# One table's rows of every third tile fetched by SyncE, one row per transfer

**Profiler page.** One profiled execution on the slowest core, in us unless ns is written; L12 is line 12 of the kernel. 1 busy time (PEld: TensorE's weight loads), 2 busy tenths in 40 slices (PEclk: granted clock), 3 DMA queues, 4 the chain that ended last, 5 costly groups with the idle time before them and its releaser, 6 DMA issues.

```text
span 687.6 us, 21713 instructions
## 1 busy us (share of the span) xinstructions
PE 629.0 (91%) x9486; PEld 566.8 (82%) x9486; DVE 480.0 (70%) x1386; ACT 306.1 (45%) x516; POOL 429.1 (62%) x439
## 2 busy tenths in 40 slices
PE   0049898999999999999999999999899999999997
PEld 0039897999999999999999999999899985544447
DVE  5779365757683856667486947557675788979894
ACT  0069353436434643554465346425443553434521
POOL 6777777777777777777777777777774000323360
PEclk9998999999999999999999999999999999999996
DMA  8973444454554545364544544545433058575730
GB/s 282 402 211 38 108 66 110 42 138 68 111 101 78 135 47 139 40 140 70 109 71 50 133 104 77 113 70 112 70 42 55 33 208 327 193 262 221 273 166 3
DMA packets 26082, 86.29 MB, mean 125 GB/s; under 512 B 10081, under 2 KB 10500, under 8 KB 21508
## 3 DMA queue, kind: packets, MB, share of 16 engines
q0 software_dynamic: 13312, 19.20, 25.3%
q1 hardware_dynamic: 12676, 65.72, 24.7%
HBM read 59.45 MB, written 25.43 MB: 123 GB/s over the span
## 4 chain that ended last, share of the span: by engine, by line
PE 70%; POOL 14%; issue 5%; DVE 5%; DMA 4%; ACT 1%; SPq 0%; DVEq 0%; ACTq 0%
PE acc L1218 16%; PE acc L1220 16%; PE acc L1219 16%; POOL nat L444 14%; DMA arena<-w1t 4%; PE yb L1286 4%; PE tp L1241 3%; PE tp L1218 2%; PE tp L1220 2%; PE tp L1219 2%; PE side L1249 1%; DVE mx_w L696 1%; PE side L1248 1%; PE acc L1297 1%; DVE spread L890 1%
## 5 line engine op out<-in xcount | busy, mean ns | idle before, releaser
L444 POOL DMA_INDIRECT nat<-table,index x416 | 395.3, 950 | 129.0 <-issue 126.2
L1218 PE MATMUL acc<-xT_sb,arena 128*128 128x128 f16 x2304 | 405.7, 220 | 7.8 <-DVE xT_sb L766 4.6
L1220 PE MATMUL acc<-xT_sb,arena 128*128 128x128 f16 x2304 | 405.9, 220 | 0.0
L1219 PE MATMUL acc<-xT_sb,arena 128*128 128x128 f16 x2304 | 405.8, 220 | 0.0
L1218 PEld LDWEIGHTS acc<-xT_sb,arena 128*128 128x128 f16 x2304 | 229.4, 100 | 9.7 <-DVE arena L774 5.4
L1219 PEld LDWEIGHTS acc<-xT_sb,arena 128*128 128x128 f16 x2304 | 226.7, 98 | 1.9
L1220 PEld LDWEIGHTS acc<-xT_sb,arena 128*128 128x128 f16 x2304 | 226.8, 98 | 0.0
L500 ACT ACTIVATE arena<-acc,vec_sb,iv_h 128x128 f32<-128x128 f32 x128 | 57.7, 457 | 176.4 <-PE acc L1298 174.6
L836 DVE SCALAR_TENSOR_TENSOR yb<-spread,vec_sb,yb 128x256 f32<-128x256 f32 x304 | 126.3, 480 | 3.1 <-DVE iv_hp L781 1.6
L452 POOL TENSOR_TENSOR arena<-arena 128x512 f16<-128x512 f32 x16 | 26.5, 1658 | 108.9 <-ACT arena L640 108.9
L699 DVE TENSOR_SCALAR bound<-tiny 128x1 f32<-128x1 f32 x38 | 5.9, 156 | 112.2 <-PE tiny L1304 91.1
(11 more groups left out here) (298 smaller groups left out, 886.5 us busy)
## 6 DMA issues: line engine op xcount, KB each, us to landing
x_spill<-nat SPq DMA_DIRECT2D x10, 1176.5 KB, 5.8
arena<-w1t SPq DMA_DIRECT2D x4, 2048.0 KB, 18.9
h_spill<-arena SPq DMA_DIRECT2D x16, 512.0 KB, 3.9
nat<-table,index POOLq DMA_INDIRECT x416, 3.5
arena<-h_spill SPq DMA_DIRECT2D x3, 2048.0 KB, 8.1
xt_spill<-xT_sb SPq DMA_DIRECT2D x4, 1216.0 KB
nat<-xt_spill SPq DMA_DIRECT2D x4, 1216.0 KB, 7.0
w_raw<-x_spill SPq DMA_DIRECT2D x4, 1176.5 KB, 5.5
```

The costliest lines, as they stand in the source:

```text
L444: nc.gpsimd.indirect_dma_start(nat[:, s, f * E:(f + 1) * E], None, table_rows, bass.IndirectOffsetOnAxis(ap=index[:, t, f:f + 1], axis=0), ...
L1218: mm(out, w(0), x(0), start=first, stop=False)
L1219: mm(out, w(0), x(1), start=False, stop=False)
L1220: return mm(out, w(1), x(0), start=False, stop=last)
```

**Old kernel.**

| what | value |
|---|---|
| median of 3 runs | 690.13 us (689.64 to 690.37) |
| profiled execution, its own time | 689.76 us |
| its span in the trace | 687.6 us |
| PE busy | 629.0 us (91%) |
| DVE busy | 480.0 us (70%) |
| POOL busy | 429.1 us (62%) |
| ACT busy | 306.1 us (45%) |
| granted PE clock, mean over the span | 0.982 of full speed |
| DMA, mean over the span | 125 GB/s |
| last indirect transfer issued | at 524.6 us |

**Computes.**

```python
# B = 2048 rows, NT = 26 tables of V = 6250 rows, E = 90, 13 numbers, D = 26 * 90 + 13 = 2353
emb = emb_tables[jnp.arange(NT)[None, :], categorical_input]
x = jnp.concatenate([emb.reshape(emb.shape[0], -1), numerical_input], axis=1)
h = _bn(jax.nn.relu(x @ w1.T + b1), g1, be1)      # 1024 wide
h = _bn(jax.nn.relu(h @ w2.T + b2), g2, be2)      # 512 wide
h = h @ w3.T + b3                                 # 256 wide
xc = x
for i in range(N_CROSS):                          # 3
    s = xc @ cross_alphas[i]
    xc = xc * s[:, None] + cross_bias[i] + xc
z = _bn(jnp.concatenate([xc, h], axis=1), bn_g, bn_b)   # _bn: over the batch
return jax.nn.sigmoid(z @ wf.T + bf)
```

**Change tried.** In tiles 3, 6, 9, 12 and 15 GpSimd issues 25 indirect transfers, and the rows of the 26th table come from SyncE: it loads 16 row numbers at a time into registers, and issues one direct transfer of 360 bytes for each of the 128 rows. The row numbers arrive as one more small input, which VectorE turns into absolute row numbers with five small operations. The tile's consumers wait for one more semaphore. The statistics of layers 2 and 3 share their buffer with the row numbers.

```diff
+    ROW_TILES = range(3, TILES, 3)
+    LOADS = 16
...
         def rest_landed(t):
-            return 16 * (NT - NA) * (t // SLOTS + 1)
+            return sum(16 * (NT - NA - (u in ROW_TILES)) for u in range(t % SLOTS, t + 1, SLOTS))
+
+        def rows_landed(t):
+            return sum(16 * PT for u in range(t % SLOTS, t + 1, SLOTS) if u in ROW_TILES)
...
             sp.dma_start(raw[:, 1:TILES, :], cat[:, 1:TILES, :]).then_inc(s_raw[1], 16)
+            sp.dma_start(row_raw, catl).then_inc(s_raw[1], 16)
             sp.dma_start(vec_sb[:, :], vec).then_inc(s_vec, 16)
...
+            def single_rows(t):
+
+                for i in range(0, PT, LOADS):
+                    _, at_rows = nc.values_load_multi_w_load_instructions(
+                        row_index[t:t + 1, i:i + LOADS], engines=[mybir.EngineType.SP], min_val=(NT - 1) * V,
+                        max_val=NT * V - 1, skip_runtime_bounds_check_because="VectorE has clamped them")
+                    for r, row in enumerate(at_rows):
+                        sp.dma_start(nat[i + r:i + r + 1, t % SLOTS, (NT - 1) * E:NT * E],
+                                     table_rows[bass.ds(row, 1), :]).then_inc(s_rows[t % SLOTS], 16)
+
             def spill(t):
                 s = t % SLOTS
                 sp.wait_ge(s_gath[s], landed(t))
                 sp.wait_ge(s_rest_in[s], rest_landed(t))
+                if t in ROW_TILES:
+                    sp.wait_ge(s_rows[s], rows_landed(t))
...
@@ -389,6 +417,14 @@
 
                     sp.wait_ge(s_yfill, turned(u - SLOTS))
                     numerical(u)
+
+                for u in (t + 2, t + 3):
+                    if u in ROW_TILES and u % 2 == (u - t) % 2:
+                        if u < SLOTS:
+                            sp.wait_ge(s_rowix, 1)
+                        else:
+                            sp.wait_ge(s_yfill, turned(u - SLOTS))
+                        single_rows(u)
                 if READS <= t < READS + BACK:
                     turned_out(t)
                 if t:
@@ -440,7 +476,7 @@
-                for f in range(NT):
+                for f in range(NT - 1 if t in ROW_TILES else NT):
...
                     act.wait_ge(s_rest_in[s], rest_landed(t))
+                    if t in ROW_TILES:
+                        act.wait_ge(s_rows[s], rows_landed(t))
...
-                dve.wait_ge(s_raw[i], 16)
+                dve.wait_ge(s_raw[i], 16 * (i + 1))
...
+                if i == 1:
+                    v.tensor_copy(row_f, row_raw)
+                    link(v.tensor_scalar(row_wrap, row_raw, 0.0, float(V), ALU.is_lt, ALU.mult))
+                    link(v.tensor_tensor(row_f, row_f, row_wrap, ALU.add))
+                    link(v.tensor_scalar(row_f, row_f, 0.0, float(V - 1), ALU.max, ALU.min))
+                    v.tensor_scalar(row_index[:, :], row_f, float((NT - 1) * V), None, ALU.add).then_inc(s_rowix, 1)
```

More of the change, by code:

```diff
@@ L1, in wide_cross_mlp @@
-def wide_cross_mlp(nc, cat, num, table, vec, const, w1t, w2t, w3t, w3n, out):
+def wide_cross_mlp(nc, cat, num, table, vec, const, w1t, w2t, w3t, catl, w3n, out):
     from contextlib import ExitStack
@@ L37, in wide_cross_mlp @@
     SLOTS = 6
+    ROW_TILES = range(3, TILES, 3)
+    LOADS = 16
+    assert min(ROW_TILES) >= 2
     SHIFT = 4
@@ L128, in wide_cross_mlp @@
         held = [*(nat[:, 2 + i, :].bitcast(f16).rearrange("p (s k r) -> p s k r", s=2, k=KT) for i in range(BACK)), *xT]
+        late = sb("late", [PT, (M2 + M3) * N2 * BN])
+        h2_stats = late[:, 0:M2 * N2 * BN].rearrange("p (m i) -> p m i", m=M2)
+        h3_stats = late[:, M2 * N2 * BN:].rearrange("p (m i) -> p m i", m=M3)
+        row_index = late[0:TILES, 0:PT].bitcast(i32)
+        row_raw, row_f, row_wrap = (nat[0:TILES, SLOTS - 1, 3 * TILES * NT + j * PT:3 * TILES * NT + (j + 1) * PT]
+                                    for j in range(3))
+        row_raw = row_raw.bitcast(i32)
         vec_sb = sb("vec_sb", [PT, vec.shape[1]])
@@ L169, in wide_cross_mlp @@
         h1_stats = sb("h1_stats", [PT, M1, TILES * BN])
-        h2_stats = sb("h2_stats", [PT, M2, N2 * BN])
-        h3_stats = sb("h3_stats", [PT, M3, N2 * BN])
         mvy = sb("mvy", [PT, KT, 2])
@@ L237, in wide_cross_mlp @@
         s_dve = sem("s_dve")
-        s_index = sem("s_index")
+        s_index, s_rowix = sem("s_index"), sem("s_rowix")
+        s_rows = [sem(f"s_rows{s}") for s in range(SLOTS)]
         s_pad = sem("s_pad")
@@ L1537 @@
         "w1t": weights(L0_rec_w1, twins=True), "w2t": weights(L0_rec_w2), "w3t": weights(L0_rec_w3),
+        "catl": np.ascontiguousarray(cat[:, nt - 1].reshape(-1, P)),
         "w3n": np.ascontiguousarray(np.asarray(L0_rec_w3).reshape(-1, P, L0_rec_w3.shape[1]).transpose(1, 0, 2)),
```

**Outcome.** The kernel now needs 4.3% more time.

| | before | after |
|---|---|---|
| median of 4 runs | 690.03 us (689.64 to 690.37) | 720.01 us (719.48 to 720.83) |
| ratio | | 1.0432, 95% interval 1.0419 to 1.0445 |
| span of the profiled execution | 687.6 us | 717.6 us |
| PE busy | 629.0 us | 636.5 us |
| granted PE clock, mean | 0.982 | 0.962 |

First the page of the changed kernel: the busy row, TensorE's busy tenths and granted clock in 40 slices of 17.9 us, and the chain that ended last.

The account below looks back on a forecast made before the run. GpSimd's gathers were taken to set TensorE's pace from about 395 us; without five of them TensorE's own work bounds it. 690.1 - 3.4 + 0.4 = 687.1 us; predicted 687.2, 8 times in 10 between 685.8 and 698.

Parts of the forecast that it names:

- What bound the kernel before: From about 395 us on, GpSimd's gathers set TensorE's pace: 32.8 us a tile against 31.3, costing TensorE 3.4 us.
- The gain, 3.4 us less 0.4 for the weights' later issue: Five gathers fewer win TensorE's 3.4 us wait; one more SyncE issue before the weight loads costs 0.3 to 0.4 us.
- The cost of a row: SyncE's one-row issues with register loads: estimated 0.35 to 0.5 us a row, 45 to 64 us for 128.
- The deadline: Tile 6's rows start at 174.9 us; the spill behind them must be done by about 241; holds to some 60 us.
- its chance of 0.26: Chance given to the whole kernel becoming slower by over 0.2%.
- The strongest way to be slower: SyncE's rows at 0.55 us, 70 us a tile: spills and writes some 10 us late, two or three stalls, about 708 us.

**Why the forecast of 687.2 us was wrong.**

**The main cause.** SyncE carries out its list in order, and a tile's 128 one-row transfers keep it for 64 to 67 us. Three spills (writes of raw tiles to DRAM) and one write of a transposed tile stand behind such blocks and come too late; ScalarE, which may not overwrite those buffers, waits 13.9 us at most and 47.2 us in all (36.9 + 10.3), does not empty TensorE's accumulators meanwhile, and TensorE stops. With the same 640 transfers, but the spills and that write let through in the middle of the block, the kernel took 685.4 us instead of 720.0. With only 96 of the 128 rows issued one by one, in the changed kernel's order, and 32 fixed rows brought by one transfer, it took 685.5 us.

**What bound the kernel before: right.** GpSimd's gathers had used up their lead from about 395 us on and TensorE paid 3.4 us for it. With the five gathers gone and one plain transfer of 128 fixed rows in their place, TensorE's idle time from 400 to 520 us fell from 3.36 to 0.20 us.

**The gain, 3.4 us less 0.4 for the weights' later issue: too small.** The kernel with one plain transfer per row tile took 685.1 us against 691.1 for the kernel before on the same chip, 6.0 us less (ratio 0.9914, 0.9898 to 0.9931). The 0.4 us did not show: the weight loads were issued 0.48 us later (3.08 us instead of 2.60), yet SyncE's write of tile 1's hidden layer, with the rows placed well, came at 136.33 us against 136.58 before. So 2.6 us more than the counted wait of 3.4 were won. Of these, 0.5 us is less idle time between 520 and 600 us, and 1.1 us is less busy time of TensorE for the same matmuls; the cause of the latter and the rest stay open.

**The cost of a row: at the upper end of the estimate and just above it.** The prediction had 0.35 to 0.5 us a row, 45 to 64 us a tile, from SyncE's issues of 0.32 us and a guess for the registers. The changed kernel's trace shows the parts, first SyncE's register loads, then what belongs to each row (min/median/max ns):

```profile
L371 SPq TENSOR_LOAD <-late x40: 1162/1253/4172, 41.8 to 515.9; - x40
```

```profile
L375 SPq FUSED_REGOPS  x640: 37/37/46, 44.8 to 523.7; - x160
L375 SPq MOVE nat<-table x640: 29/29/29, 44.8 to 523.8; - x160
L375 SPq DMA_DIRECT2D nat<-table x640: 224/225/333, 44.9 to 523.8; - x160
```

From row to row 0.41 us pass (188.83, 189.24 us), and every 16 rows 1.25 us for the load. That makes 62.3 to 62.8 us for the 128 from the first transfer on, and the first load of a block comes on top, with 1.2 to 4.2 us. Tile 6's block ran from 178.7 to 242.4 us, 63.7 us, the shortest of the five; the longest, tile 15's, ran from 456.9 to 524.1 us, 67.2 us. The Trainium skill, "DMA: Bandwidth & Descriptors", section "Latency and other measured facts", gives some 600 ns as the least that a load into registers takes; this trace has 1,162 ns as its shortest, for 16 of them, which does not contradict it.

**The deadline: the step that failed.** The prediction said that the spill of tile 5 must be done by about 241 us and that all holds up to some 60 us a tile. ScalarE's timeline of the kernel before shows when the overwriting instruction of tile 5 in fact ran:

```profile
229.41 2.25 ACT L530 ACTIVATE nat<-nat,pqt 128x2353 f32<-128x2353 f32 x1
232.17 0.46 ACT L500 ACTIVATE arena<-acc,vec_sb,iv_h 128x128 f32<-128x128 f32 x1 [0.52 <-PE acc L1298]
232.53 2.25 ACT L530 ACTIVATE nat<-nat,pqt 128x2353 f32<-128x2353 f32 x1
```

The second of these overwrites tile 5, at 232.5 us, 8.5 us earlier than the prediction had it. How long a spill takes from issue to landing in that kernel (min/median/max):

```profile
DMA to landing us min/median/max: 5.5/5.8/6.3
```

So it had to be issued by 232.5 - 5.8 = 226.7 us. SyncE was free for the rows at about 175 us. That leaves 51.7 us, not 60. A block of 63.7 us misses that by 12. The spill also took longer behind the block, where SyncE had issued the hidden layer's write just before it: 7.3 us from its issue at 242.9 to ScalarE's start at 250.2. ScalarE waited 11.4, 13.9 and 11.6 us for its three spills. TensorE stopped later than ScalarE did: for ScalarE's 13.9 us it stood 10.1. The kernel with 96 single rows shows the edge. Its spill of tile 5 was issued at 225.7 us, ScalarE waited 0.45 us for it, and TensorE did not stop:

```profile
232.51 2.26 ACT L571 ACTIVATE nat<-nat,pqt 128x2353 f32<-128x2353 f32 x1 [0.45 <-DMA x_spill<-nat]
```

With the right deadline about half of the prediction's own estimate of 45 to 64 us would already have meant stalls, and slower deserved more than its chance of 0.26.

The prediction worked the times out for two of the five tiles, 6 and 12. Tile 12's block did hold, with no wait for the transposed tile's write behind it. The other losses stand behind the blocks of tiles 3 and 9, a spill each, and of tile 15, where a transposed tile's write came 10.3 us late.

**The strongest way to be slower: the mechanism right, the size not.** The prediction's losing case was spills and writes some 10 us late, two or three stalls of TensorE, 708 us, at 70 us a tile. It came at 64 to 67 us a tile, four times, and cost 34.6 us against the kernel with the writes let through (720.0 and 685.4 us). By the two traces (spans 717.6 and 682.5 us) 26.4 us of the 35.1 are more idle time of TensorE: 81.1 us, which is 717.6 - 636.5, against 54.7, which is 682.5 - 627.8. The other 8.7 us are more busy time for the same 9,486 matmuls, 636.5 instead of 627.8 us. That part the prediction did not mention: after the stop of 10.1 us the granted clock was 0.50, 1.2 GHz, and the first layer's matmuls followed one another every 0.11 us; with the clock back at 1.00 it was every 0.06 us. The Trainium skill, "TensorE: Matmul & The Clock Gate", section "Part 1: The HAM clock gate", describes a gate that lets half of the pulses through once TensorE has been idle; the trace agrees, with 0.50 behind the stop and 1.00 before it.

**What to carry to other kernels.**

Work given to an engine whose list runs in order must be costed as a block, and the question is not whether the engine has idle time for it but what stands behind it: for each entry, take from the consumer's own timeline when it ran before, subtract the transfer's landing time, and compare. Every block has its own deadline and is to be worked out by itself. Here the slack at tile 6 was 51.7 us; blocks of 64 to 67 us made the kernel 30 us slower, and blocks of about 48 us, or the long ones with the entries moved into their middle, made it 4.6 and 5.7 us faster than the kernel before. Where a consumer also serves TensorE, a late transfer costs the stop and then some time at half clock on top, here 8.7 us over four stops.

**What was not expected of the hardware.**

- The price of a one-row issue hangs on where the row goes. From DRAM to SBUF SyncE spent 0.225 us in the transfer instruction, 0.41 us from row to row; from DRAM to DRAM 0.79 us and 0.99 us, so that 128 rows took 140 us instead of 62.6. The packets of SyncE's queue grow with it: 13,988 with the rows going to SBUF and 31,908 with them going to DRAM, against 12,676 without rows, that is about 2 and 30 for each row, 32 packets left over. That the packets are what makes the issue longer is likely, but no run varies them alone. The Trainium skill, "DMA: Bandwidth & Descriptors", section "Why a DMA increments its semaphore by 16 and not by 1", says that a transfer is spread over the largest number of engines, 16 at most, that divides the slowest dimension larger than one on both sides, and that each of them adds a semaphore write. From DRAM to DRAM this agrees: 90 words go to 15 engines, which is 15 packets of data and 15 for the semaphore, 30 as counted. The 2 packets for a row to SBUF would be one engine; why the 90 words are not spread there as well, no run shows.
- The first load of row numbers in a block took 2.90, 1.16, 3.95, 1.18 and 4.17 us in the five blocks, the usual load 1.25 us. No run here shows why three of them took longer.
